# Rounding both batches of a group together in cross attention, with VectorE negating the weight chunks

## The diff under test

In cross attention the FP8 rounding of the first seven groups runs once per group on both batches (1024 columns instead of 512), in buffers for both; the last group's two batches are still rounded one by one. The product with the smoothing scale stays one per batch. The output projection lags 8 steps instead of 6, with four buffers of its input, and the order of VectorE's pieces within a step and in the tail is another. The negations of the 16 chunks that fall in this stage are done by VectorE at the end of its step. Two loads of weights come a step later, and one in the next stage. In the first MoE GpSimd makes the first root ahead of a fetch, and TensorE runs 4 matmuls on zeros before each batch's transposes, instead of 10 before the first.

```diff
@@ -149,8 +149,8 @@
     PAUSES = (5, 11)
 
     LOADS = {
-        "c": {**{u: [28 + u] for u in range(8)}, **{u: [27 + u] for u in range(9, 16)}},
-        "d": {-1: [43, 44], 0: [45, 46], 1: [47], 2: [48, 49], 3: [50], 4: [51], 5: [52], 6: [53], 7: [54]},
+        "c": {**{u: [28 + u] for u in range(8)}, **{u: [26 + u] for u in range(10, 16)}},
+        "d": {-1: [42, 43, 44], 0: [45, 46], 1: [47], 2: [48, 49], 3: [50], 4: [51], 5: [52], 6: [53], 7: [54]},
         "e": {-1: [55, 56], 0: [57], 1: [58], 2: [59]},
     }
     LOWERS = {
@@ -612,14 +612,17 @@
 
     @block.gpsimd
     def _(pool):
+        def root(g):
+            pool.wait_ge(var_ok, g + 1)
+            pool.tensor_tensor(rstd[:, g:g + 1], var[:, g:g + 1], k.half[:, 0:1], ALU.pow).then_inc(rstd_ok, 1)
         if rms:
             pool.memset(mv[:], 0.0).then_inc(consts, 1)
             w.planned(pool, tag, -1)
+            root(0)
         else:
+            root(0)
             w.fetch(pool, w.BEFORE - 1)
-        for g in range(B):
-            pool.wait_ge(var_ok, g + 1)
-            pool.tensor_tensor(rstd[:, g:g + 1], var[:, g:g + 1], k.half[:, 0:1], ALU.pow).then_inc(rstd_ok, 1)
+        root(1)
         pool.memset(logit[:], -BIG).then_inc(consts, 1)
         pool.memset(taken[:], -BIG).then_inc(consts, 1)
         if m.clipped:
@@ -684,9 +687,11 @@
 
     @block.tensor
     def _(pe):
-        k.keep_clock(pe, 10)
+        k.keep_clock(pe, 4 if last_batch else 10)
         pe.wait_ge(k.small_in, k.SMALL)
         for g in range(B):
+            if g and last_batch:
+                k.keep_clock(pe, 4)
             pe.wait_ge(norm_ok, g + 1)
             for c in range(DC):
                 mm = pe.transpose(TP[:, g, c * P:(c + 1) * P], norm[:, g, c * P:(c + 1) * P], ident[:])
@@ -1279,7 +1284,8 @@
     rsum = sb("rsum", [P, 2, 4])
     prob = sb("prob", [P, 2, 4, P])
     probT = sb("probT", [P, 2, 4, P])
-    cat = sb("cat", [P, 2, 1 if cross else 2, 4, P], BF16)
+    CATS = 4 if cross else 2
+    cat = sb("cat", [P, CATS, 1 if cross else 2, 4, P], BF16)
     QKV, TQ, S, PT, O, F = ps[:, 0:2, :], ps[:, 2:4, :], ps[:, 4, :], ps[:, 5, :], ps[:, 6, :], ps[:, 7, :]
     q4 = QKV[:, 0, :].rearrange("p (h d) -> p h d", d=P)
     rest = QKV[:, 1, :].rearrange("p (h d) -> p h d", d=P)
@@ -1301,8 +1307,9 @@
         mv = sb("mv", [P, 2, NH, 2])
         var = sb("var", [P, 2, NH])
         rstd = sb("rstd", [P, 2, NH])
-        y = sb("y", [P, 4, P], BF16)
-        big = sb("big", [P, 4, P], F16)
+        y = sb("y", [P, 2, B, 4, P], BF16)
+        big = sb("big", [P, B, 4, P], F16)
+        PAIRED = STEPS - 2
         hws = k.cross.hw
         stats_ok, mv_ok, var_ok, rstd_ok, q_out, kv_out, o_read, rounding = k.sems(
             f"{tag}a", "stats_ok mv_ok var_ok rstd_ok q_out kv_out o_read rounding")
@@ -1481,7 +1488,7 @@
                         weights = w.part(wpart, n + j // 2, at, at + D)
                     else:
                         weights = w.part(wpart, n + 1, j * D, (j + 1) * D)
-                    mm = pe.matmul(F[:, b * D:(b + 1) * D], cat[:, u % 2, opart, j, :], weights,
+                    mm = pe.matmul(F[:, b * D:(b + 1) * D], cat[:, u % CATS, opart, j, :], weights,
                                    start=False, stop=True, skip_group_check=True)
             if b == B - 1:
                 mm.then_inc(w.used, PER)
@@ -1490,10 +1497,10 @@
         project_q, project_kv = project(0), project(1)
         if cross:
             stages = [(0, project_q), (0, project_kv), (1, turn_qk), (2, scores), (3, turn_prob), (4, weighted),
-                      (6, out_proj)]
-            tail = [(scores, 1), (turn_qk, 0), (out_proj, 5), (weighted, 3), (turn_prob, 2), (scores, 0),
-                    (turn_prob, 1), (weighted, 2), (out_proj, 4), (out_proj, 3), (weighted, 1), (turn_prob, 0),
-                    (out_proj, 2), (weighted, 0), (out_proj, 1), (out_proj, 0)]
+                      (8, out_proj)]
+            tail = [(scores, 1), (turn_qk, 0), (out_proj, 7), (weighted, 3), (turn_prob, 2), (out_proj, 6),
+                    (scores, 0), (turn_prob, 1), (weighted, 2), (out_proj, 5), (out_proj, 4), (weighted, 1),
+                    (turn_prob, 0), (out_proj, 3), (out_proj, 2), (weighted, 0), (out_proj, 1), (out_proj, 0)]
         else:
             tail = [(project_q, 0), (project_kv, 0), (turn_qk, 1), (scores, 1), (turn_prob, 2), (turn_qk, 0),
                     (out_proj, 3), (weighted, 2), (scores, 0), (turn_prob, 1), (out_proj, 2), (weighted, 1),
@@ -1569,7 +1576,7 @@
                 act.wait_ge(*summed(u - 2))
             act.activation(cat[:, u % 2, 0].rearrange("p h q -> p (h q)"), O, ACT.Copy).then_inc(cat_hi, 1)
         if cross:
-            stages = [(0, evac_q), (0, evac_kv), (0, negate), (1, evac_qk), (2, exps), (3, evac_prob)]
+            stages = [(0, evac_q), (0, evac_kv), (1, evac_qk), (2, exps), (3, evac_prob)]
             tail = [(exps, 1), (evac_qk, 0), (evac_prob, 2), (evac_prob, 1), (exps, 0), (evac_prob, 0)]
         else:
             tail = [(concat, 3), (value, 0), (evac_qk, 1), (negate, 0), (evac_prob, 2), (evac_qk, 0), (exps, 1),
@@ -1650,21 +1657,31 @@
 
         def smoothed(u):
             dve.wait_ge(o_ok, u + 1)
-            if u >= 1:
-                dve.wait_ge(cat_ok, u)
+            if u >= 2 * B:
+                dve.wait_ge(cat_ok, (group(u) - 1) * B)
             c = group(u)
-            dve.tensor_tensor(y[:], O.rearrange("p (h q) -> p h q", h=4),
+            dve.tensor_tensor(y[:, c % 2, batch(u)], O.rearrange("p (h q) -> p h q", h=4),
                               k.cross.smooth[:, c * 4:(c + 1) * 4, None].to_broadcast([P, 4, P]),
                               ALU.mult).then_inc(o_read, 1)
 
         def rounds(step):
 
             def f(u):
-                dve.wait_ge(*((o_read, u + 1) if step == 0 else (rounding, 4 * u + step)))
-                if step == 4 and u >= 2:
-                    dve.wait_ge(*summed(u - 2))
-                ins = ROUND_FP8[step](dve, y[:], big[:], cat[:, u % 2, 0])
-                ins.then_inc(*((cat_ok, 1) if step == 4 else (rounding, 1)))
+                if u < PAIRED:
+                    if batch(u) != B - 1:
+                        return
+                    n, many, which = group(u), B, slice(0, B)
+                else:
+                    n, many, which = PAIRED // B + u - PAIRED, 1, slice(batch(u), batch(u) + 1)
+                dve.wait_ge(*((o_read, u + 1) if step == 0 else (rounding, 4 * n + step)))
+                if step == 1 and u >= B:
+                    dve.wait_ge(cat_ok, u + 1 - many)
+                if step == 4 and u >= CATS:
+                    dve.wait_ge(*summed(u - CATS))
+                at = group(u) % 2 * B
+                ins = ROUND_FP8[step](dve, y[:, group(u) % 2, which], big[:, which],
+                                      cat[:, at + which.start:at + which.stop, 0])
+                ins.then_inc(*((cat_ok, many) if step == 4 else (rounding, 1)))
             return f
 
         def second_part(u):
@@ -1673,14 +1690,17 @@
                               cat[:, u % 2, 0].rearrange("p h q -> p (h q)"), ALU.subtract).then_inc(cat_ok, 1)
 
         if cross:
-            rounding_steps = [smoothed] + [rounds(i) for i in range(len(ROUND_FP8))]
-            stages = [(1, normed), (3, reciprocal), (5, rounding_steps[0]), (0, statistics(0)), (5, rounding_steps[1]),
-                      (0, statistics(1)), (5, rounding_steps[2]), (0, aggregate), (5, rounding_steps[3]),
-                      (0, variance), (2, minimum), (5, rounding_steps[4]), (5, rounding_steps[5])]
-            rounded = lambda n: [(f, n) for f in rounding_steps]
-            tail = [(normed, 0), (reciprocal, 2), (minimum, 1), *rounded(4), (reciprocal, 1), *rounded(3)[:4],
-                    (minimum, 0), *rounded(3)[4:], *rounded(2)[:4], (reciprocal, 0), *rounded(2)[4:], *rounded(1),
-                    *rounded(0)]
+            def negate_here(u):
+                for n in w.NEGATES[tag].get(u, ()):
+                    w.negate_on_vector(dve, n)
+            r = [rounds(i) for i in range(len(ROUND_FP8))]
+            stages = [(1, normed), (3, reciprocal), (5, smoothed), (0, statistics(0)), (6, r[2]), (0, statistics(1)),
+                      (6, r[3]), (0, aggregate), (5, r[0]), (0, variance), (2, minimum), (6, r[4]), (5, r[1]), (0, negate_here)]
+            rounded = lambda n: [(f, n) for f in r]
+            tail = [(normed, 0), (reciprocal, 2), (smoothed, 4), (minimum, 1), (r[0], 4), (r[1], 4), (r[2], 5), (r[3], 5),
+                    (r[4], 5), (r[2], 4), (r[3], 4), (r[4], 4), (smoothed, 3), (reciprocal, 1), (minimum, 0),
+                    *rounded(3), (smoothed, 2), (r[0], 2), (r[1], 2), (r[2], 2), (reciprocal, 0), (r[3], 2),
+                    (r[4], 2), (smoothed, 1), *rounded(1), (smoothed, 0), *rounded(0)]
         else:
             scaled, rotary_q, rotary_k = scale(dve), rotary(0), rotary(1)
```

## The program it belongs to

```python
def _div_clamp_fp8(x, scale):
    y = jnp.clip(x / scale, -448.0, 448.0)
    y = y.astype(jnp.bfloat16).astype(jnp.float32)
    return y.astype(jnp.float8_e4m3fn).astype(jnp.float32)
...
q  = _ln(_fp8_linear(ln_out, wq, ...))    # 16 heads of 128, 8 groups
qx = _ln(_fp8_linear(ln_out, wqx, ...))
k  = _ln(_fp8_linear(ln_out, wk, ...));  v = _fp8_linear(ln_out, wv, ...)
kx, vx = split(cond @ w_kv_x.T);  kx = _ln(kx)
core = softmax(q @ k.T / sqrt(128)) @ v
xout = softmax(qx @ kx.T / sqrt(128)) @ vx
catq = _div_clamp_fp8(concat([core, xout]), proj_smooth)
out  = catq @ wproj.T * (proj_in_scale * proj_w_scale)
```

## The kernel as it stood

| | |
|---|---|
| time, median of 3 runs | 391.32 us (390.85 to 391.61) |
| profiled execution | 393.67 us; span of its slowest core 391.9 us |
| spans of the cores | 384.4 to 391.9 us, granted clock 0.974 to 0.996 |
| busy over the span | PE 358.0 us (91%), DVE 276.5 (71%), ACT 247.6 (63%), POOL 149.6 (38%) |
| busy from 180 to 190 us | PE 9.85, DVE 9.75, ACT 9.28, POOL 5.41 us of 10; DMA share 0.73 |
| busy from 150 to 156 us | PE 4.19, DVE 3.81, ACT 5.97, POOL 3.15 us of 6; DMA share 0.48 |
| negations by ScalarE (L211) | 52 times, 70.2 us, mean 1356 ns |
| chain of waits, by engine | PE 38%, DVE 21%, issue 18%, POOL 12%, DMA 6%, ACT 4% |

### One profiled run, no edit

How to read it: one execution, slowest core, us unless ns; L and a number is a source line. 1 busy time by engine, 2 the same in 40 slices (tenths; PEclk the granted TensorE clock), 3 DMA queues, 4 the chain that set the end, 5 groups by cost and what they waited for, 6 DMA issues and landing times.

```text
span 391.9 us, 8041 instructions; the slowest of 8 cores (384.4 to 391.9 us)
## 1 busy us (share of the span) xinstructions
PE 358.0 (91%) x2814; PEld 284.1 (73%) x2814; DVE 276.5 (71%) x855; ACT 247.6 (63%) x556; POOL 149.6 (38%) x199
## 2 busy tenths in 40 slices
PE   8999899999999878799999978776999879999996
PEld 3688478888874457688888866354766648888885
DVE  5866478999986867799999999655457444444444
ACT  1767067475556859989999983175778636653231
POOL 4343204224144154666565554274364231320000
PEclk9999799999999989999999999999799998999999
DMA  5999998999999996988675961739999953998000
GB/s 98 126 156 153 154 143 114 158 156 154 155 157 148 154 128 77 128 97 115 83 100 87 132 85 14 122 42 164 159 162 124 148 70 78 143 149 114 2 0 28
DMA packets 20808, 44.82 MB, mean 114 GB/s; under 512 B 4240, under 2 KB 5280, under 8 KB 20768
## 3 DMA queue, kind: packets, MB, share of 16 engines
q0 software_dynamic: 17280, 43.00, 77.9%
q1 hardware_dynamic: 3344, 1.04, 1.5%
q10 hardware_dynamic: 144, 0.26, 0.2%
HBM read 87.02 MB, written 0.26 MB: 223 GB/s over the span
## 4 chain that ended last, share of the span: by engine, by line
PE 38%; DVE 21%; issue 18%; POOL 12%; DMA 6%; ACT 4%; DVEq 0%; POOLq 0%; ACTq 0%
PE ps L716 15%; PE ps L753 5%; POOL ca_rstd L1353 5%; DVE ca_nq L1617 4%; DMA w_upper<-in_b_w 4%; DVE ca_stats L1591 3%; PE ps L104 3%; POOL w_upper L195 3%; PE ps L1421 3%; PE ps L1484 3%; POOL w_lower L220 3%; DMA w_upper<-in_e_w 2%; PE ps L1449 2%; DVE ca_y L1656 2%; DVE ca_mv L1601 1%
## 5 line engine op out<-in xcount | busy, mean ns | idle before, releaser
L716 PE MATMUL ps<-m_XT,w_upper 128*128 128x256 bf16 x512 | 87.1, 276 | 0.4 <-DVE m_XT L816 0.2
L211 ACT ACTIVATE w_lower<-w_upper 128x1536 bf16<-128x1536 bf16 (+2 forms) x52 | 70.2, 1356 | 3.8 <-DMA w_upper<-in_e_w 3.8
L716 PE MATMUL ps<-m_XT,w_lower 128*128 128x256 bf16 x256 | 70.5, 275 | 0.0
L716 PEld LDWEIGHTS ps<-m_XT,w_upper 128*128 128x128 bf16 x512 | 50.5, 99 | 7.4 <-DVE m_XT L816 1.0
L753 PE MATMUL ps<-w_upper,m_hT 128*128 128x256 bf16 x256 | 43.6, 273 | 0.8 <-DVE x L911 0.6
L1421 PE MATMUL ps<-w_upper,ct_xs 128*128 128x256 bf16 (+1 forms) x256 | 34.2, 249 | 1.1 <-DVE ct_xs L1199 1.1
L753 PE MATMUL ps<-w_lower,m_hT 128*128 128x256 bf16 x128 | 34.9, 273 | 0.0
L676 ACT ACTIVATE m_hT<-m_hid 128x512 bf16<-128x512 f32 x32 | 20.0, 626 | 22.2 <-DVE m_hid L877 15.3
L220 POOL DMA_DIRECT2D w_lower<-in_b_w x16 | 14.0, 872 | 47.1 <-ACT w_lower L211 31.8
L104 PE MATMUL ps<-still 128*128 128x512 bf16 x98 | 29.6, 444 | 1.2 <-DVE still L99 1.2
L890 DVE TENSOR_TENSOR m_hT<-m_hid,m_hT 128x512 bf16<-128x512 f32 x32 | 22.0, 687 | 11.9 <-ACT m_hT L676 11.9
(11 more groups left out here) (244 smaller groups left out, 912.2 us busy)
## 6 DMA issues: line engine op xcount, KB each, us to landing
w_upper<-in_b_w POOLq DMA_DIRECT2D x16, 384.0 KB, 13.0
w_lower<-in_b_w POOLq DMA_DIRECT2D x16, 384.0 KB, 12.2
w_upper<-in_e_w POOLq DMA_DIRECT2D x16, 384.0 KB, 10.0
w_lower<-in_e_w POOLq DMA_DIRECT2D x16, 384.0 KB, 10.4
w_upper<-in_c_w POOLq DMA_DIRECT2D x16, 320.0 KB, 8.5
w_lower<-in_c_w POOLq DMA_DIRECT2D x16, 320.0 KB, 6.0
w_upper<-in_d_w POOLq DMA_DIRECT2D x4, 384.0 KB, 7.4
w_lower<-in_d_w POOLq DMA_DIRECT2D x4, 384.0 KB, 7.0
```

The costliest lines, as they stand in the source:

```text
L211: act.activation(self.parts[1][:, s, cols], self.parts[0][:, s, cols], ACT.Copy, scale=-1.0).then_inc(self.negated, 1)
L716: mm = pe.matmul(GU[:, 2 * (u % 2) + half, blocks(f)], w.part(a, FIRST + u, at, at + P), XT[:, b, ch, :], start=(ch == 0 and (a, b) == PRO ...
```

## Expected

The prediction took VectorE, with almost no idle time, to bound the steady steps of cross attention, and ScalarE to be on the path in the first steps. Terms: +1.7 - 1.5 - 1.2 - 0.4 = -1.4 us, giving 389.9 us, range 387.0 to 392.8.

## On the chip

Slower: a run takes 0.93% more time than it did.

The kernel became slower: 394.5 us (393.78 to 395.09, 4 runs) against 391.09 us before (390.65 to 391.61, 4 runs) in the same comparison, a ratio of 1.0093 with the 95% interval [1.0064, 1.0121], about +3.6 us. The profiled execution of after took 394.63 us; its slowest core has a span of 392.8 us at a granted clock of 0.982.

A forecast was written before the change was run, and what follows sets the result against it.

The forecast's parts named there:

- a quarter of a microsecond: Steady part of cross attention: VectorE's normalising was said to wait this long per step for the root on GpSimd.
- A steady step grows by 0.15 us, +1.7 us over ten: Cross attention's steady steps: VectorE's added negation, about 0.42 us, outweighs about 0.3 us saved by paired rounding.
- Saved issue: Paired rounding on VectorE in cross attention: halving the instructions saves about 0.3 us of issue and latency per step.
- The relief of ScalarE shortens the first steps by 1.5 us: First steps of cross attention: without negations on ScalarE, the 6.68 us step falls to about 5.7, two others by 0.3.
- The tail gains 1.2 us: Tail of cross attention: last exponentials no longer queue behind single rounds, one pair replaces two rounds; about -1.2 us.
- The start of the first MoE gains 0.4 us: Start of first MoE: eight clock-keeping matmuls for ten save about 0.7 us, the later fetch may return half; -0.4 us.
- The way to the other side: Strongest contrary case, whole kernel: negation costs 0.5 us over fourteen steps, no relief at head or tail, first MoE starves; 394.0 us.
- head and tail: First steps and end of cross attention, forecast to gain 1.5 us and about 1.2 us.

## Afterwards

### Why the prediction was wrong

Forecast were 389.9 us and a gain; measured are 394.5 us, +0.93% [0.64, 1.21], outside the range of 387.0 to 392.8.

The main cause is in the steps of cross attention: from the first to the last root they take 91.0 us on every core, against 88.3 before in the mean of the cores. In each step VectorE computes a variance, GpSimd makes the root from it, and VectorE may normalise only then, 1.64 us after the variance was issued. What VectorE runs inside that window costs nothing until it is full; what it runs outside lengthens the step. The tuned order filled it almost exactly, with 0.09 us of idle time per step (0.9 us over ten steps). The prediction had a quarter of a microsecond: it spread 3.2 us of waiting over 14 steps, all of which falls into the first three of them (0.88, 1.05 and 1.30 us), ahead of the steady part. The change disturbs this from both sides:
- The negation comes on top in a full window. Moved alone, it lengthened the window to 1.88 us and the step from 6.00 to 6.23 us, and the kernel took 393.88 us against 390.96, nearly as much as the whole change costs.
- Pairing thins out the window and thickens the rest. The addition, which had filled 0.45 us of each window, ran doubled and ahead of the variance. With the change as it is, but the negations back on ScalarE, two steps took 12.35 us instead of 12.0 although VectorE's busy time fell from 49.03 to 46.37 us in 50, its idle time ahead of the normalising rose from 0.9 to 4.8 us in ten steps. The kernel took 393.73 us against 390.28, of which 1.7 us is in these steps and 1 us in the tail.
- Together two steps take 12.63 us. In half of the steps (the even ones, with the mask in the window) pairing had left 0.55 us of idle time in the window, and the negation goes in free. In the other half (the odd ones, with the subtraction) the window grows from 1.63 to 1.85 or 1.92 us. That is part of why two kernels with about 0.9% each don't add up to 1.8%; the rest is that the tail's loss is in the one with pairing and in the whole change alike. Ten steps are 1.0 us longer with the negations on VectorE than with them back on ScalarE (62.8 and 61.8 us), and an estimated 0.6 of it is no work of VectorE: in the odd steps GpSimd's root took 1.55 to 1.62 us instead of 1.35. There the negation, from its start to that of the normalising, took 0.56 us at 1280 columns and 0.64 at 1536, against 0.41 and 0.47 where the root kept its 1.35 us; the sum is over the four odd windows ahead of the last root.

Point by point:
- "A steady step grows by 0.15 us, +1.7 us over ten": the sign was right and the size was not, since the sum weighed VectorE's added and saved work and had no window in it. Ten steps went from 60.0 to 62.8 us. Even steps were said to get a little shorter than 6.0 us and odd ones to reach about 6.5; from one normalising to the next they are 5.87 and 6.68 to 6.76 us (from root to root 6.07 to 6.17 and 6.48). Saved issue was sized well: the slots of the five instructions fell from 1.34 us for each batch to 2.16 us for two, 0.26 us per step where 0.3 was said. But it was counted as time gained, while without the negations on VectorE the longer wait for the root took 0.6 us back in every two steps, and the gaps of 0.1 us behind the last statistics and behind their aggregation, which the mask and the scale used to fill, another 0.2.
- "The relief of ScalarE shortens the first steps by 1.5 us": on the core that was read, the step of 6.68 us fell to 6.27 and not to 5.7, and the first five steps together became 0.5 us shorter. On five of the eight cores that step was 0.4 us shorter before the change already, and there the first five steps became 0.2 us longer in all; the mean of the cores went from 28.27 to 28.22 us. With the negations alone moved, the step took 6.0 to 6.1 us on every core, so the relief took away only what three cores had had above that. That ScalarE was busy throughout those steps (5.97 us of 6) was taken for its being the bound.
- "The tail gains 1.2 us": it lost 1.3 us, 21.6 against 20.3. The tail was booked as a gain because VectorE had fewer instructions there. Not followed were VectorE's waits for TensorE's weighted values (1.10 us ahead of one pair), the longer run of a pair ahead of the next product, the last reciprocal that stands behind paired instructions, and TensorE's order with two output projections ahead of the last weighting; the last product waited 0.17 us for TensorE and was 1.5 us late against the last root. Bringing the last minimum 0.5 us forward left the tail at 21.8 us, rounding the seventh group singly left it at 21.5 us or more. The cause among these stays open.
- "The start of the first MoE gains 0.4 us": alone this part gave a ratio of 0.9998 [0.9965, 1.0032]. The forecast read 4.47 us for ten matmuls on a core with a granted clock of 0.50 there; the same ten took 2.32 us on two cores that had 1.00. The first root of cross attention came at 135.4 us with this part and at 135.6 without it. The forecast gain can't be told from none.
- The way to the other side (VectorE bounds every step, the negation costs its full 0.5 us in each, head and tail give no relief, the first MoE starves) named 394.0 us, and 394.5 came; being slower by over 0.2% had a chance of 0.28. Its first and its third part held. The nearness of the number is in part luck: the negation alone cost 0.23 us a step, the start of the first MoE nothing that can be measured, and the tail lost where this way only denied it a gain.

The terms as measured in the mean of the cores are +2.7 us for the steps (+2.8 for the ten steady ones, nothing for the head), +1.3 for the tail and nothing for the start; they sum to +4.0 us, beside +3.6 by the ratio.

The step that turned the sign is the booking of head and tail as gains of 2.7 us together, because an engine there was relieved or had fewer instructions, without following which wait ends last: the head gave nothing and the tail cost 1.3 us. The term of the steady steps, +1.7 us, was too small by 1.1 us beside it, since it had no window for the root.

### What to carry to other kernels

In a software pipeline that is bound by one engine, look for the round trips it makes to another engine, and count work inside such a window and outside separately: merging instructions can empty a window, and an added instruction is free only as far as the window is not full. Two changes that use up the same slack must be measured one at a time, since each may cost as much as both. A wait that is read on the slowest core alone may be one that most cores don't have; look at a second core before booking its relief. When the lag of a stage grows, go through the fixed lists of the drain on every engine, and through the loads that wait for its buffers.

### What the runs showed of the hardware

A paired instruction of VectorE costs less than two, but the gain in a full stream is smaller than the durations suggest: the clamp takes 276 ns at 512 columns and 394 at 1024, while its slot in the stream, from its start to that of the next instruction, goes from 0.19 to 0.31 us, since neighbours overlap. So pairing saved 0.07 us per clamp, and not the 158 ns that the durations give. The Trainium skill, page "VectorE: DVE Perf Modes", section "The TRN2 errata — SBUF-src ops pay a fixed extra latency per instruction", measures the fixed part of a bf16 copy in SBUF at about 150 cycles; at the 0.96 GHz that it gives, that is an estimate of 156 ns. The two durations agree with it (118 ns for the second 512 columns leave 158 ns fixed), and the slots show that about half of it is hidden when another instruction follows.

The root on GpSimd took 1.34 or 1.35 us in each of the last eleven steps of before, and 1.55 to 1.62 us in the five odd ones of the last ten steps of the changed kernel. The timelines of VectorE and GpSimd in after, one odd and one even step:

```profile
202.36 0.56 DVE L202 TENSOR_SCALAR w_lower<-w_upper 128x1536 bf16<-128x1536 bf16 x1
...
208.23 0.42 DVE L202 TENSOR_SCALAR w_lower<-w_upper 128x1024 bf16<-128x1024 bf16 x1
```

```profile
201.33 1.62 POOL L1360 TENSOR_TENSOR ca_rstd<-ca_var,half 128x6 f32<-128x6 f32 x1 [0.83 <-DVE ca_var L1616]
...
207.48 1.35 POOL L1360 TENSOR_TENSOR ca_rstd<-ca_var,half 128x6 f32<-128x6 f32 x1 [1.07 <-DVE ca_var L1616]
```

In the odd step the negation was under way when the root would have ended, at 202.68 us, and the root ended 0.03 us behind the negation. In the even step the negation was over at 208.65 us, before the root's end at 208.83, and the root took its usual time. With all of the change but the negations on VectorE, the root took 1.35 us in both kinds of step. With the negations alone moved, the negation started 0.13 us before the root's end and went on behind it, and the root took 1.35 us too. So being under way at the root's end is not enough; in the stretched ones the negation had started 0.32 us before the usual end. What in the root's last 0.3 us is touched stays open.

The Trainium skill, page "SBUF — State Buffer", section "Who interferes with whom", says that VectorE and GpSimd share a pair of ports, and that when an instruction of VectorE in a two-port mode meets one of GpSimd, whichever issued first has the pair for its whole length and blocks the other fully. The negation, bf16 in SBUF, is of the kind that the page lets into such modes. The trace does not bear the rule out for this root: it had started 1.03 us before the negation, and the negation still ran its 0.56 us beside it, as long as it took next to an unstretched root (0.55 us); it was the root that ended late.

The longer root costs time, though VectorE was itself busy until 202.92 us and normalised at 203.00. The slot of this negation of 1536 columns was 0.64 us (202.36 to 203.00), and 0.47 us next to an unstretched root, where the normalising could start while the negation's end still overlapped it. That is an estimated 0.17 us in such a step, and 0.15 us at 1280 columns.
